# Feed-forward of a gated cross-attention block: another order of work on GpSimd and VectorE, and more slots for SiLU, up and down

**Profile.** How to read it: one execution, slowest core, us unless ns; L and a number is a source line. 1 busy time by engine, 2 the same in 40 slices (tenths; PEclk the granted TensorE clock), 3 DMA queues, 4 the chain that set the end, 5 groups by cost and what they waited for, 6 DMA issues and landing times. The chain is left out here.

```text
span 2169.5 us, 38828 instructions
## 1 busy us (share of the span) xinstructions
PE 2049.5 (94%) x13834; PEld 1350.3 (62%) x13834; DVE 1535.7 (71%) x3909; ACT 990.3 (46%) x2280; POOL 343.6 (16%) x382
## 2 busy tenths in 40 slices
PE   3599999999999999999999999999999969999997
PEld 1367777777777777777777777777777733333332
DVE  6776767676666676777777777777676648888884
ACT  6343334444433433443343344334333327777775
POOL 0100000000000000000000000000000017777773
PEclk9799999999999999999999999999999989999998
DMA  9343434434343434345454545554342443444443
GB/s 329 98 97 60 98 83 97 90 90 90 90 98 81 104 81 102 91 109 108 110 111 114 112 110 112 108 115 101 78 107 55 109 120 81 102 96 107 104 100 75
DMA packets 522965, 223.53 MB, mean 103 GB/s; under 512 B 469937, under 2 KB 474033, under 8 KB 522673
## 3 DMA queue, kind: packets, MB, share of 16 engines
q1 hardware_dynamic: 522800, 221.36, 44.1%
HBM read 87.03 MB, written 23.07 MB: 51 GB/s over the span
## 5 line engine op out<-in xcount | busy, mean ns | idle before, releaser
L550 ACT ACTIVATE QK<-ps 128x512 f16<-128x512 f32 x256 | 152.8, 597 | 983.5 <-PE ps L915 983.5
L926 PE MATMUL ps<-w_v,xcT 128*128 128x512 f16 x1536 | 380.3, 386 | 14.7 <-DVE VO L673 9.2
L915 PE MATMUL ps<-xcT,w_q 128*128 128x256 f16 x3072 | 379.7, 274 | 8.5 <-DVE w_q L719 8.5
L915 PE MATMUL ps<-xcT,w_k 128*128 128x256 f16 x3072 | 380.2, 274 | 0.0
L961 PE MATMUL ps<-w_o,OT 128*128 128x512 f16 x1536 | 374.5, 380 | 0.0
L915 PEld LDWEIGHTS ps<-xcT,w_q 128*128 128x128 f16 x3072 | 301.7, 98 | 98.5 <-issue 9.0
L915 PEld LDWEIGHTS ps<-xcT,w_k 128*128 128x128 f16 x3072 | 302.2, 98 | 36.4
L811 DVE SCALAR_TENSOR_TENSOR QK<-ps,QK 128x512 f16<-128x512 f32 x256 | 176.8, 691 | 197.7 <-ACT QK L550 197.7
L558 ACT ACTIVATE Pf<-ps,nb_,bscl 128x256 f32<-128x256 f32 x512 | 283.1, 561 | 38.7 <-DVE nb_ L791 37.8
L1414 PE MATMUL fps<-w_v,xT 128*128 128x512 bf16 x1024 | 241.3, 383 | 24.8 <-DMA xT<-xq 18.4
L961 PEld LDWEIGHTS ps<-w_o,OT 128*128 128x128 f16 x1536 | 150.7, 98 | 179.6 <-issue 1.9
(11 more groups left out here) (113 smaller groups left out, 1885.5 us busy)
## 6 DMA issues: line engine op xcount, KB each, us to landing
craw<-in_ctx_dram SPq DMA_DIRECT2D x16, 512.0 KB, 3.8
xraw<-in_x_dram SPq DMA_DIRECT2D x16, 512.0 KB, 4.5
VO<-in_L_xattn_Wo_dram SPq DMA_DIRECT2D x8, 1024.0 KB, 6.7
resid<-in_x_dram SPq DMA_DIRECT2D x16, 512.0 KB, 4.2
PT<-Ps SPq DMA_TRANSPOSE x512, 2.5
x<-resid SPq DMA_DIRECT2D x16, 512.0 KB, 3.0
VO<-in_L_ffn_w_gate_dram SPq DMA_DIRECT2D x32, 256.0 KB, 2.9
VO<-in_L_ffn_w_up_dram SPq DMA_DIRECT2D x32, 256.0 KB, 2.9
```

Of the source, the lines that this page charges most:

```text
L915: done = nc.tensor.matmul(QKp[i % 2][:, side * S:(side + 1) * S], w[:, pw, kt, i * P:(i + 1) * P], xcT[:, par, side, pm, kt, :], start=(kt ...
L926: done = nc.tensor.matmul(bank[:, :], xcT[:, par, 1, pm, kt, t * P:(t + 1) * P], w_view["v"][:, pw, kt, group * 512:(group + 1) * 512], st ...
```

**Starting point.**

| | before |
|---|---|
| time, median of 3 runs (lowest to highest) | 2172.78 us (2170.72 to 2173.34) |
| profiled execution: its time, its span | 2171.31 us, 2169.5 us |
| busy, share of the span: TensorE matmul, VectorE, ScalarE, GpSimd | 94%, 71%, 46%, 16% |
| granted TensorE clock, mean over the span | 0.981 |
| feed-forward stretch 1940 to 2040 us: TensorE, VectorE, ScalarE, GpSimd busy | 95.10, 82.30, 75.02, 73.93 us of 100 |

**Reference program.**

```python
def activation_quant(x):                    # per token
    s = 127 / clip(max(abs(x), axis=-1), 1e-5)
    return clip(round(x * s), -128, 127) / s

def weight_quant(w):                        # ternary, one scale
    s = 1.0 / clip(mean(abs(w)), 1e-5)
    return clip(round(w * s), -1, 1) / s

def bit_linear(x, w):
    return einsum('bsh,oh->bso', activation_quant(x), weight_quant(w))

def ffn(x, w_gate, w_up, w_down, ln_weight):
    h = silu(bit_linear(x, w_gate)) * bit_linear(x, w_up)
    h = ln_weight * (h * rsqrt(mean(h * h, axis=-1) + 1e-6))
    return bit_linear(h, w_down)

x = x + tanh(g_xattn) * attention(layernorm(x), ctx)
x = x + tanh(g_ffn) * ffn(layernorm(x), ...)
```

**Patch.** On GpSimd, `hidden_rstd` of the tile before goes ahead of the first `weighted` of a tile, and the rounding of x (`round_x`) moves from the end of the step that makes its statistics into the next step, right behind that step's first `weighted`. On VectorE, `h_sum` goes ahead of the last `z_max` of the tile before, and `h_scale` ahead of the first `z_max` of the current tile. SiLU results, `hidden` results and up banks get four slots each instead of two, and the down product two banks instead of one. The down matmuls wait for the two halves of the turned hidden tile one by one.

```diff
--- before.py
+++ after.py
@@ -1055,8 +1055,8 @@
         xc = sb("xc", [P, 2, D], F32)
         xq = sb("xq", [P, 2, D], BF16)
         xT = sb("xT", [P, 2, KD, P], BF16)
-        sg = sb("sg", [P, 2, CH], F32)
-        hf = sb("hf", [P, 2, CH], F32)
+        sg = sb("sg", [P, NC, CH], F32)
+        hf = sb("hf", [P, NC, CH], F32)
 
         z = sh.r["k"][:, 0, :].bitcast(F32).rearrange("p (b n) -> p b n", b=2)
         junk = sb("junk", [P, 2, CH], BF16)
@@ -1070,7 +1070,7 @@
         xst = sb("xst", [P, 2, 16], F32)
         hst = sb("hst", [P, 2, 24], F32)
         ps = [ctx.enter_context(nc.psum_tensor(f"fps{i}", [P, 512], F32)) for i in range(8)]
-        Gp, Up, Yp = ps[0:2], ps[2:4], ps[6]
+        Gp, Up, Yp = ps[0:2], ps[2:6], ps[6:8]
 
         ydq_done = sem("ydq_done")
         lnw_in, gate_in, gate_tanh = sem("lnw_in"), sem("gate2_in"), sem("gate2_tanh")
@@ -1080,7 +1080,8 @@
         xT_in = [sem(f"xT_in{slot}") for slot in range(2)]
         g_done, u_done, silu_done, h_done, sq_done, z_done = (sem(n) for n in ("g_done", "u_done", "silu_done", "h_done", "sq_done", "z_done"))
         hs_done = {n: sem(f"h_{n}") for n in ("max", "sum", "veps", "rstd", "allmax", "clip", "inv", "scale", "dq", "round", "int")}
-        hT_in, y_done, y_out, stored = (sem(n) for n in ("hT_in", "fy_done", "fy_out", "stored"))
+        y_done, y_out, stored = (sem(n) for n in ("fy_done", "fy_out", "stored"))
+        hT_in = [sem(f"hT_in{half}") for half in range(2)]
         block = ctx.enter_context(nc.Block())
 
         x1_tiles = x1.rearrange("(t p) d -> t p d", p=P)
@@ -1139,7 +1140,7 @@
                 wait(sp, y_done, t)
                 for half in range(2):
                     wait(sp, hs_done["int"], 2 * t + half + 1)
-                    sp.dma_start_transpose(hT[:, half * 8:half * 8 + 8, :], hq[:, i, half * I // 2:(half + 1) * I // 2]).then_inc(hT_in, 16)
+                    sp.dma_start_transpose(hT[:, half * 8:half * 8 + 8, :], hq[:, i, half * I // 2:(half + 1) * I // 2]).then_inc(hT_in[half], 16)
 
             turn_x(0, 0)
             for t in range(TILES + 2):
@@ -1184,26 +1185,26 @@
                 wait(pool, h_done, n + 1)
                 if c == 0:
                     wait(pool, hs_done["int"], 2 * (t - 1))
-                nc.gpsimd.tensor_tensor(z[:, i, c * CH:(c + 1) * CH], hf[:, c % 2, :], lnw[:, c * CH:(c + 1) * CH], ALU.mult).then_inc(z_done, 1)
+                nc.gpsimd.tensor_tensor(z[:, i, c * CH:(c + 1) * CH], hf[:, c, :], lnw[:, c * CH:(c + 1) * CH], ALU.mult).then_inc(z_done, 1)
 
             def step(t, i, has=(1, 1, 1, 1, 1)):
                 x2, x1_, now, last, _ = has
-                if now:
-                    weighted(t, i, 0)
                 if last:
                     hidden_rstd(t - 1, 1 - i)
+                if now:
+                    weighted(t, i, 0)
+                if x1_:
+                    round_x(t + 1, 1 - i)
                 if x2:
                     quant_x(t + 2, i)
                 if now:
                     weighted(t, i, 1)
                     weighted(t, i, 2)
                     weighted(t, i, 3)
-                if x2:
-                    round_x(t + 2, i)
-
-            for t in range(2):
-                quant_x(t, t)
-                round_x(t, t)
+
+            quant_x(0, 0)
+            round_x(0, 0)
+            quant_x(1, 1)
             pool.wait_ge(lnw_in, 16)
             run(pool, step)
 
@@ -1224,22 +1225,22 @@
                 if c == 0:
                     wait(act, hs_done["sum"], t - 1)
                 wait(act, sq_done, n - 1)
-                nc.scalar.activation(junk[:, c % 2, :], hf[:, c % 2, :], ACT.Square, accum_out=hst[:, i, 4 + c:5 + c]).then_inc(sq_done, 1)
+                nc.scalar.activation(junk[:, c % 2, :], hf[:, c, :], ACT.Square, accum_out=hst[:, i, 4 + c:5 + c]).then_inc(sq_done, 1)
 
             def hidden_int(t, i):
                 wait(act, hs_done["round"], t + 1)
-                wait(act, hT_in, 32 * (t - 1))
                 for half in range(2):
+                    wait(act, hT_in[half], 16 * (t - 1))
                     cols = slice(half * I // 2, (half + 1) * I // 2)
                     nc.scalar.activation(hq[:, i, cols], z[:, i, cols], ACT.Copy, bias=-MAGIC).then_inc(hs_done["int"], 1)
 
             def silu(t, i, c):
                 n = NC * t + c
                 wait(act, g_done, n + 1)
-                wait(act, h_done, n - 1)
+                wait(act, h_done, n - NC + 1)
                 if c == 0:
                     wait(act, xs_done["dq"], 2 * t + 2)
-                nc.scalar.activation(sg[:, c % 2, :], Gp[c % 2][:, :], ACT.Silu, scale=xdq[:, i, 0:1]).then_inc(silu_done, 1)
+                nc.scalar.activation(sg[:, c, :], Gp[c % 2][:, :], ACT.Silu, scale=xdq[:, i, 0:1]).then_inc(silu_done, 1)
 
             def step(t, i, has=(1, 1, 1, 1, 1)):
                 _, x1_, now, last, last2 = has
@@ -1314,9 +1315,9 @@
                 n = NC * t + c
                 wait(dve, silu_done, n + 1)
                 wait(dve, u_done, n + 1)
-                wait(dve, z_done, n - 1)
-                wait(dve, sq_done, n - 1)
-                nc.vector.scalar_tensor_tensor(hf[:, c % 2, :], Up[c % 2][:, :], xdq[:, i, 1:2], sg[:, c % 2, :],
+                wait(dve, z_done, n - NC + 1)
+                wait(dve, sq_done, n - NC + 1)
+                nc.vector.scalar_tensor_tensor(hf[:, c, :], Up[c][:, :], xdq[:, i, 1:2], sg[:, c, :],
                                                ALU.mult, ALU.mult).then_inc(h_done, 1)
 
             def z_max(t, i, c):
@@ -1353,24 +1354,25 @@
             def result(t, i):
                 slot = x1t[:, bass.ds(t % XS, 1), :].rearrange("p a d -> p (a d)")
                 wait(dve, y_done, t + 1)
-                nc.vector.scalar_tensor_tensor(slot, Yp[:, :], hst[:, i, 15:16], slot, ALU.mult, ALU.add).then_inc(y_out, 1)
+                nc.vector.scalar_tensor_tensor(slot, Yp[i][:, :], hst[:, i, 15:16], slot, ALU.mult, ALU.add).then_inc(y_out, 1)
 
             def step(t, i, has=(1, 1, 1, 1, 1)):
                 x2, x1_, now, last, last2 = has
                 if now:
                     hidden(t, i, 0)
                 if last:
+                    h_sum(t - 1, 1 - i)
                     z_max(t - 1, 1 - i, NC - 1)
-                    h_sum(t - 1, 1 - i)
                 if x2:
                     x_stats(t + 2, i)
                 if last:
                     h_max(t - 1, 1 - i)
                 if now:
                     hidden(t, i, 1)
-                    z_max(t, i, 0)
                 if last:
                     h_scale(t - 1, 1 - i)
+                if now:
+                    z_max(t, i, 0)
                 if x1_:
                     x_dequant(t + 1, 1 - i)
                 if x2:
@@ -1408,17 +1410,18 @@
                 n = NC * t + c
                 if c == 0:
                     wait(pe, xT_in[i], x_landed(t, i))
-                for w, bank, gone, done in ((wgT, Gp, silu_done, g_done), (wuT, Up, h_done, u_done)):
-                    wait(pe, gone, n - 1)
+                for w, bank, gone, count, done in ((wgT, Gp[c % 2], silu_done, n - 1, g_done), (wuT, Up[c], h_done, n - NC + 1, u_done)):
+                    wait(pe, gone, count)
                     for k in range(KD):
-                        last = nc.tensor.matmul(bank[c % 2][:, :], xT[:, i, k, :], w[:, k, c * CH:(c + 1) * CH], start=(k == 0), stop=(k == KD - 1))
+                        last = nc.tensor.matmul(bank[:, :], xT[:, i, k, :], w[:, k, c * CH:(c + 1) * CH], start=(k == 0), stop=(k == KD - 1))
                     last.then_inc(done, 1)
 
-            def down(t):
-                wait(pe, y_out, t)
-                wait(pe, hT_in, 32 * (t + 1))
+            def down(t, i):
+                wait(pe, y_out, t - 1)
                 for k in range(KI):
-                    last = nc.tensor.matmul(Yp[:, :], hT[:, k, :], wdT[:, k, :], start=(k == 0), stop=(k == KI - 1))
+                    if k % (KI // 2) == 0:
+                        wait(pe, hT_in[k // (KI // 2)], 16 * (t + 1))
+                    last = nc.tensor.matmul(Yp[i][:, :], hT[:, k, :], wdT[:, k, :], start=(k == 0), stop=(k == KI - 1))
                 last.then_inc(y_done, 1)
 
             for j in range(3):
@@ -1432,7 +1435,7 @@
                     gate_up(t, i, 1)
                     gate_up(t, i, 2)
                 if last2:
-                    down(t - 2)
+                    down(t - 2, i)
                 if now:
                     gate_up(t, i, 3)
```

More of the change, by code:

```diff
@@ L1186, in weighted @@
                     wait(pool, hs_done["int"], 2 * (t - 1))
-                nc.gpsimd.tensor_tensor(z[:, i, c * CH:(c + 1) * CH], hf[:, c % 2, :], lnw[:, c * CH:(c + 1) * CH], ALU.mult).then_inc(z_done, 1)
+                nc.gpsimd.tensor_tensor(z[:, i, c * CH:(c + 1) * CH], hf[:, c, :], lnw[:, c * CH:(c + 1) * CH], ALU.mult).then_inc(z_done, 1)
             def step(t, i, has=(1, 1, 1, 1, 1)):
```

(6 more changed lines are left out.)

**Forecast.** The prediction took a loop through ScalarE's rounding and the scale, 11.49 us a step, as the bound; 0.85 us less in each of about 29 steps, 25 us, gave 2148 us, range 2139 to 2162 us.

**Effect.** Faster: a run takes 1.1% less time than it did.

| | before | after |
|---|---|---|
| median (runs) | 2173.06 us (4) | 2149.78 us (4) |
| ratio to before, 95% interval | | 0.9894 (0.9879 to 0.9910) |
| span of the profiled execution | 2169.5 us | 2148.8 us |
| first rounding of a hidden tile on ScalarE starts at | 1797.61 us | 1796.80 us |
| last of the 32 roundings starts at | 2149.58 us | 2130.97 us |

The kernel became faster by 1.06%, about 23 us. Of the 20.7 us between the two profiled spans, 17.8 us lie in the steps, 2.1 us behind the last rounding and 0.8 us ahead of the first.

A forecast was written before the change was run, and what follows sets the result against it.

The forecast's parts named there:

- The pace was not TensorE's: Feed-forward step before: TensorE needs 10.1 to 10.4 us for 48 matmuls, under the 11.49 us step, so doesn't set pace.
- a loop through ScalarE's rounding of a hidden tile, the next SiLU, its product and the scale: Feed-forward step before: rounding, next tile's first SiLU, product, sums, scale, next rounding were said to take 11.49 us.
- the first maximum, with its wait for a weighting behind the rounding of x: VectorE ahead of the scale chain: 0.51 us wait plus 0.69 us reduction; about 1.0 us would leave the loop.
- the chain starts right behind the second product: VectorE, new order: scale chain can start behind the product ending at about 1990.75 instead of at 1991.86.
- A new step of 10.65 us: Feed-forward: 10.5 us after the loop's cut, taken as 10.65 for little slack; 0.85 us less in about 29 steps.
- the new loop through x: Feed-forward, new order: weighting 1.27, rounding 1.50, turning 2.4 us, gate and up, product, scale; estimated 9.8 us, below the period.
- the added slots would let TensorE run through its short waits: TensorE in the feed-forward: extra slots, second down bank and halves let it run ahead; no separate size given.
- A small cost at the start and a gain at the end: Rounding x of tile 1 later costs a little; halves give about as much back in the last two down products.
- The slower side, a loop through x of 11.7 us: GpSimd and DMA held up some 1.9 us together: 11.7 us a step, 2179 us; chance of slower 0.07.

**Why the prediction was right: the new order took 0.63 us out of each steady step.**

**Cause.** The new order of GpSimd's and VectorE's lists made the whole gain in pace, and both lists are needed. With the order alone the kernel took 2155.62 us (ratio 0.9926), with steps of 10.87 us as in the changed kernel; with only the added slots, down bank and halves it took 2171.38 us (ratio 0.9987), with steps of 11.50 us as before. With VectorE's new order but GpSimd's old one it took 2187.15 us (ratio 1.0075), and with GpSimd's new order but VectorE's old one 2173.97 us (ratio 1.000). Each list has two moves, and no run takes these apart.

**The pace was not TensorE's.** This step held for the kernel before: by its weight loads (4.20 us for 20) TensorE needs some 10.1 us for a step's 48 matmuls, and the step took 11.50.

**Which loop set the pace.** The prediction named a loop through ScalarE's rounding of a hidden tile, the next SiLU, its product and the scale. This step failed: that path had slack, as VectorE stood 0.51 us behind its last product. The loop that closed, in 11.49 us, ran over VectorE and GpSimd: scale chain, fourth product, fourth weighting, rounding of x, first weighting, and then the first maximum and the reciprocal root, which ended at 1991.95 and 1991.75, just as the next chain started at 1991.86. ScalarE's idle time of 2.77 us ahead of each rounding was the result of the late chain; after the change 0.98 to 1.36 us are left.

**What the new order took away.** The prediction named the first maximum, with its wait for a weighting behind the rounding of x. That was half of it; the root it left out. With the maximum moved and the root left late, VectorE stood 1.94 us for the root and the step grew to 12.09 us. With both lists new the chain starts right behind the second product, as was forecast.

**The size of a step.** A new step of 10.65 us was forecast, 10.87 was measured: 0.63 us off each steady step instead of 0.85, and 17.8 us over all 31 steps in the profiles, where about 25 had been forecast. The term that was mis-sized is the new loop through x (weighting, rounding, turning, first gate and up, product, scale), which was put at 9.8 us a step and so under the new pace. Its real form spans two tiles: turned x, three gate and up pairs, the down product, the fourth gate, its SiLU, the conversion to integers, the next tile's first SiLU and product, sums, root, weighting, rounding of x and turning. It measures 21.74 us for two steps. With the fourth gate and up ahead of the down product, so that this product leaves the loop, the slow one of two steps fell from 11.06 to 10.76 us, the mean step to 10.72 us, and the time to 2144.23 us. What sets these 10.72 us is open.

**Slots and run-ahead.** That the added slots would let TensorE run through its short waits was wrong as far as the pace goes: with two slots the steps were 10.67 and 11.07 us, with four 10.68 and 11.06. On top of the new order the slots, the down bank and the halves were worth 5.8 us in time (2155.62 to 2149.78). The two issues of 1.24 us that waiting by halves takes out of the chain behind the last rounding make 2.5 us of it; no run takes the rest apart.

**Start and end.** A small cost at the start and a gain at the end were taken to cancel. In the profiles the end gave 2.1 us. No cost shows at the start, where the first rounding began 0.8 us earlier, but that is no gain of the change either: two kernels whose lists at the start are the same (the kernel before and the one with only the slots, bank and halves) began it 4.7 us apart, at 1797.61 and 1802.28 us. The end also depends on TensorE's granted clock: the last 16 matmuls took 3.63 us at 1.00 (2.4 GHz) with GpSimd's order put back, and 6.42 us in the changed kernel, at 0.59 and 0.78 in its last two stretches of 6 us, partly the lower level of 1.2 GHz. In both TensorE had just stood 3.4 us for the turned tile; why the clock differed is open.

So it is in part luck that 2149.78 us lies within 2 us of the 2148 forecast: the steps gave 7 us less than forecast, the end gave 2.1 us that had been set against a cost, and the medians differ by 23.3 us where the profiled spans differ by 20.7. The slower side, a loop through x of 11.7 us, did not come: the step was 10.87 us.

**What to carry to other kernels.**

In a pipeline of in-order engines, follow the pace as a loop from one step's operation to the same operation of the next step, over every engine's list, and look for loops that close only after two steps: this one took 21.74 us for two. An engine that waits long (here ScalarE, 2.77 us a step) need not lie in the loop that closes. Where an operation waits for two engines that finish within 0.2 us of each other, moving one of them alone may gain nothing or cost: here it was +0.75% with only VectorE's list new and 0 with only GpSimd's, of a change that gave 1.06% together. More buffers did nothing for the pace here, in the old order (11.50 us a step) and in the new (10.87 us).

**What the runs showed of the hardware.**

The rounding of x to integers on GpSimd took 1.50 us in its old place and 1.66 or 1.74 us in its new one, with the same operands. What goes with it is VectorE's subtraction of the mean from x. In the new place the subtraction (0.49 us) runs beside the rounding. In the kernel before it does so only once, at the start of the feed-forward, and that rounding alone took 1.73 us, the other 31 took 1.50. Once in the changed kernel it was the subtraction that grew, to 0.68 us, and the rounding stayed at 1.50. Two lines of the kernel before, then two of the changed one:

```profile
1775.48 0.49 DVE L1287 TENSOR_SCALAR xc<-x1t,xst 128x512 f32<-128x512 f32 x1
...
1775.61 1.73 POOL L1176 TENSOR_SCALAR xq<-xc 128x512 bf16<-128x512 f32 x1 [0.19 <-POOL xc L1172]
```

```profile
1787.31 1.50 POOL L1177 TENSOR_SCALAR xq<-xc 128x512 bf16<-128x512 f32 x1 [0.20 <-POOL xc L1173]
...
1787.52 0.68 DVE L1288 TENSOR_SCALAR xc<-x1t,xst 128x512 f32<-128x512 f32 x1
```

With GpSimd's order alone put back, the rounding has VectorE's second product (0.74 us) beside it instead, and took 1.50 us, so it is not just any work on VectorE that slows it.

The Trainium skill, "SBUF — State Buffer", section "SBUF: two separate sides", says that VectorE and GpSimd share a pair of ports, held by one of them for a whole instruction, while the other waits, when VectorE works in a two-port mode or reads two tensors there. The trace agrees that the two instructions disturb each other, but not with a wait for the whole of one: the subtraction took 0.49 us in the midst of a rounding that had started before it, and the growth of 0.16 to 0.24 us is less than either instruction. Whether the subtraction works in a two-port mode, no run here shows.
